# A two-layer hybrid block: the first batch written out ahead of its loop, with the NF4 weights made inside it

## The chip, the cores and the metric

The kernel runs on one core of a Trainium2 chip. The metric is the device time of one execution in microseconds (us); several executions are timed, and their median counts. Lower is better.

## The reference

Input is x, 4 batches of 512 tokens by 512 features. Eight residual blocks follow one another, each on a layernorm of x; the layernorm has no weights.

```python
x = x + attn_a(ln(x))     # causal, 32 heads of 16, rotary
x = x + ffn(ln(x))        # low rank: U1, V1, silu gate, U2, V2
x = x + attn_b(ln(x))     # latent: 12 query and 4 key/value dims
x = x + ffn(ln(x))        # same weights
x = x + ssm(ln(x))        # selective scan, 1024 inner, 16 states
x = x + nf4(ln(x))        # 512x512, 4-bit codes, absmax per 64
x = x + gqa(ln(x))        # causal, 32 heads on 8 key/value groups
x = x + nf4(ln(x))        # same weights
```

The grouped attention reads keys and values of a view in which batches are mixed, so the kernel makes all four batches' keys and values before any batch enters it. The NF4 weights are `NF4[codes] * absmax`, with 16 levels, one of which is zero.

## The kernel before, in words

All engines run their own instruction streams and meet by semaphores. There are two loops over the four batches. A **first pass** does, per batch, attention A, feed-forward 1, latent attention M, feed-forward 2, the scan, the NF4 layer, and the keys and values of the grouped attention, which go to DRAM with x. A **second pass** does, per batch, the grouped attention and the NF4 layer. On SP three iterations of each are a loop and the last is written out; on the other engines all four first passes are a loop, and three of the second passes (lines 1889 to 2078).

Between passes every engine waits in `next_pass` (line 1902) for a go of its own. SP gives the four of them in `end_pass` (line 1786), after the next pass's first layernorm has been copied and the semaphores cleared. Each engine then jumps back to its loop's first instruction.

**Setup.** SP issues every load in one order (`setup_sync`, line 1618): x of batch 0, the NF4 codes and absmax (12 loads), cosines and sines, the latent weights (8 small Wv, Wo, bias, output bias), then some twenty constants from U1 and V1 to A_log; then `load_a_weights` (line 1802), four of 1 MB each, and the wait for them. A layernorm and a weight combination come ahead of the first pass too:

- TensorE (`setup_tensor`, line 1707) combines Wv with Wo and makes a bias row, and waits for VectorE's `bias_made` to reach 2 before it transposes the first layernorm.
- VectorE (`setup_vector`, line 1683) spreads the latent bias, then makes three of the four 128-row chunks of the NF4 weights, then adds the bias row, limits A_log, and negates its exponential (ScalarE, `setup_scalar`). Only then does it turn to the first layernorm.
- GpSimd (`setup_gpsimd`) makes masks, then the fourth chunk.

`dequantize` (line 1598) makes a chunk: per level, a compare-and-scale of the codes into a temporary (L1607) and an addition into the chunk (L1611), 14 pairs and one single one, then a product with absmax (L1614). Every instruction waits for the one before it.

In a **feed-forward** (`feed_tensor`, line 1094, `feed_scalar`, `feed_vector`, line 1147) eleven slices of the inner dimension go through TensorE (gate and up), ScalarE (silu), VectorE (one product, L1152) and TensorE again. GpSimd makes each layernorm's reciprocal deviation (`ln_gpsimd`, L402 and L404), adds bias rows to x, and clears the tables of attention M at the beginning of feed-forward 1 (`latent_gpsimd`). In attention M VectorE takes row maxima (L708) and scales.

Tensors share one arena by address. The codes, absmax and temporaries lie in 20480 to 25600, where attention A has its keys and values, so they must be done ahead of the first pass.

Of the kernel before, what the change touches and what calls it, by code (L numbers as in the profile page):

```python
# [52 lines left out]
class Memory:  # L53


    def __init__(self, nc, ctx):
# [129 lines left out]
        self.alog = a(19588, NM * NS).rearrange("p (m n) -> p m n", m=NM)  # L186
# [53 lines left out]
class Signals:  # L240


    def __init__(self, once, each):
        self.n_consts = 16 * 22
# [572 lines left out]
def project_vector(dve, m, s, a):  # L817
    dve.wait_ge(s.consts_loaded, s.n_consts)
# [328 lines left out]
def feed_vector(dve, m, s, f):  # L1147
# [233 lines left out]
def scan_scalar(act, m, s):  # L1381
    for j in range(NM):
# [215 lines left out]
def dequantize(eng, m, s, c, absmax, loaded, steps, done, tmp, code):  # L1598


    w = m.nf4w[:, c, :]
    eng.wait_ge(loaded, 48)
    n = done
    for v, value in enumerate(NF4):
        if value == 0.0:
            continue
        eng.tensor_scalar(w if v == 0 else tmp, code, float(v), value, ALU.is_equal, ALU.mult).then_inc(steps, 1)  # L1607
        n += 1
        eng.wait_ge(steps, n)
        if v:  # L1610
# [3 lines left out]
    eng.tensor_tensor(w, w, absmax, ALU.mult).then_inc(s.nf4_ready, 1)  # L1614
    return n


def setup_sync(sp, m, s, t):
# [10 lines left out]
    for c in range(NC):  # L1629
        load(m.nf_codes[c], t["codesT"][c * P:(c + 1) * P, :], s.codes_loaded[c])  # L1630
        for z in range(2):
            load(m.nf_absmax[c][64 * z:64 * z + 64, :],
                 t["absmaxT"][2 * c + z:2 * c + z + 1, :].to_broadcast([64, D]), s.codes_loaded[c])
    load(m.cos[:, :], t["cos"])
    load(m.sin[:, :], t["sin"])
# [6 lines left out]
    load(m.bo_row, row(t["bo_lat"]), s.latent_loaded)  # L1642
    load(m.U1[:, :, :], t["U1"].rearrange("(c p) r -> p c r", p=P))
# [23 lines left out]
def setup_gpsimd(pool, m, s):  # L1667
# [12 lines left out]
    dequantize(pool, m, s, 3, m.nf_absmax[3], s.codes_loaded[3], s.nf_steps_gpsimd, 0, m.nf_tmps[1], m.nf_codes[3])  # L1680


def setup_vector(dve, m, s):
    dve.wait_ge(s.latent_loaded, 11 * 16)
# [11 lines left out]
    dve.tensor_scalar(m.A[:, :, :], m.A[:, :, :], -1.0, None, ALU.mult).then_inc(s.bias_made, 1)  # L1696


def setup_scalar(act, m, s):
    act.wait_ge(s.consts_loaded, s.n_consts)  # L1700
    act.wait_ge(s.alog_held, 1)
    act.activation(m.A[:, :, :], m.alog, ACT.Exp).then_inc(s.a_exp, 1)
    act.wait_ge(s.wcomb_made, 1)
    act.activation(m.wcomb[:, :], m.bank[:, 0, :], ACT.Copy).then_inc(s.wcomb_copied, 1)


def setup_tensor(pe, m, s):

    pe.wait_ge(s.ident_made, 5)
    pe.wait_ge(s.latent_loaded, 11 * 16)  # L1710
# [8 lines left out]
    pe.wait_ge(s.bias_made, 2)  # L1719
# [5 lines left out]
def build(nc, t, out):  # L1725
    with ExitStack() as ctx:
# [49 lines left out]

        def clear(sp, semaphores):
# [45 lines left out]
        def first_pass(sp, b, last):  # L1823
# [13 lines left out]
            next_lap(sp, att.values(), LN_A)  # L1837
            latent_sync(sp, m, s, attM)
# [42 lines left out]
        def _(sp):  # L1881
            sp.dma_start(m.next_x, rows_of(t["x"][0])).then_inc(s.next_loaded, 16)
            setup_sync(sp, m, s, t)
            load_a_weights(sp)
# [4 lines left out]
            with sp.Fori(0, B - 1) as b:  # L1889
                first_pass(sp, b, False)  # L1890
# [6 lines left out]
            with sp.Fori(0, B - 1) as b:  # L1897
# [9 lines left out]
        def _(pool):  # L1907
# [3 lines left out]
            with pool.Fori(0, B):  # L1911
# [15 lines left out]
                next_pass(pool, "pool")  # L1927
            grouped_gpsimd(pool, m, s)
# [9 lines left out]
            with pool.Fori(0, B - 1):  # L1938
# [4 lines left out]
        def _(act):  # L1943
# [3 lines left out]
            with act.Fori(0, B):  # L1947
                project_scalar(act, m, s, attA)
                attend_scalar(act, m, attA)
                output_scalar(act, m, attA)  # L1950
# [14 lines left out]

            def second_pass_scalar(last):
# [8 lines left out]
            with act.Fori(0, B - 1):  # L1975
# [4 lines left out]
        def _(dve):  # L1980
# [3 lines left out]
            with dve.Fori(0, B):  # L1984
                project_vector(dve, m, s, attA)
                attend_vector(dve, m, attA)
                residual_vector(dve, m, s, LN_A, attA.out_made, lambda t: t % 2)
                feed_vector(dve, m, s, ff1)
# [4 lines left out]
                feed_vector(dve, m, s, ff2)  # L1993
# [7 lines left out]
                next_pass(dve, "dve")  # L2001

# [14 lines left out]
            with dve.Fori(0, B - 1):  # L2017
# [4 lines left out]
        def _(pe):  # L2022
# [29 lines left out]
            with pe.Fori(0, B):  # L2052
# [14 lines left out]

            def second_pass_tensor(last):
# [8 lines left out]
            with pe.Fori(0, B - 1):  # L2077
# [71 lines left out]
```

## Time and profile before

| what | us |
|---|---|
| median of 3 runs | 3726.6 |
| lowest and highest run | 3721.62 and 3727.51 |
| the profiled execution, its own time | 3718.83 |
| its span, first to last instruction | 3717.1 |

The profile is of one execution. Its page gives busy time per engine, the granted TensorE clock and the chain that ended last; further views give waits, timelines and windows. PE is TensorE, PEld its weight loads, DVE VectorE, ACT ScalarE, POOL GpSimd, SP the engine whose queue issues all loads. A letter q behind an engine means its sequencer, not its arithmetic. `[1.40 <-X]` behind an instruction is the idle time of its engine just before it and what ended it.

### The profile page before, as it was taken

Reading aid. Unit: us, or ns where it says so; the run is one execution under the profiler, and the core shown is the slowest. Engines: PE = TensorE matmul, PEld = TensorE weight load, DVE = VectorE, ACT = ScalarE, POOL = GpSimd, SP = SyncE. Lnnn points to the kernel's source line nnn. Section 1 sums busy time; section 2 is a strip of 40 time slices with the busy share of each in tenths; the row PEclk is TensorE's granted clock in tenths of the full one; section 3 lists DMA queues with packets and bytes.
Section 4 is the critical chain, followed back from the end, with each engine's and each line's share of the span. In section 5 each row is a group of like instructions: output and inputs, shape, how many; then the busy total and the mean of one; then the engine's idle time right before and its main releaser. Section 6 shows DMA issues by size and latency. Waiting matters only on the chain.

```text
span 3717.1 us, 46025 instructions
## 1 busy us (share of the span) xinstructions
PE 3287.8 (88%) x17108; PEld 1661.1 (45%) x17152; DVE 2361.4 (64%) x3121; ACT 1654.3 (45%) x3015; POOL 997.1 (27%) x768
## 2 busy tenths in 40 slices
PE   0897898999978989999789899897898897998999
PEld 0452244664522446645224466452244663444544
DVE  7645548966455489664554896645548975474554
ACT  0343627633436276334362763343627633342523
POOL 5010016840100168401001684010016840101010
PEclk6899999998999999989999999898999998999999
DMA  4220001122200010222000112220001013112020
GB/s 138 81 73 10 1 1 35 35 76 86 73 10 1 1 35 35 76 87 73 10 1 1 35 35 75 87 73 10 2 1 35 34 52 76 43 39 80 11 60 13
DMA packets 138683, 158.13 MB, mean 43 GB/s; under 512 B 49886, under 2 KB 99802, under 8 KB 138330
## 3 DMA queue, kind: packets, MB, share of 16 engines
q1 hardware_dynamic: 138457, 155.09, 13.2%
q8 instruction: 146, 2.39, 0.3%
q14 instruction: 80, 0.65, 0.1%
HBM read 101.43 MB, written 11.27 MB: 30 GB/s over the span
## 4 chain that ended last, share of the span: by engine, by line
PE 72%; DVE 10%; ACT 7%; issue 5%; DMA 4%; SPq 2%; ACTq 0%; DVEq 0%; POOL 0%; another core or an unknown queue 0%; POOLq 0%
PE banks L652 7%; PE banks L635 6%; PE banks L603 6%; PE banks L1335 6%; PE banks L1345 5%; PE banks L1115 4%; DVE row_max L708 3%; PE banks L1263 3%; PE banks L1250 3%; PE banks L956 3%; PE banks L810 3%; DMA arena<-in_wo 3%; PE banks L423 2%; ACT arena L771 2%; PE banks L1105 2%
## 5 line engine op out<-in xcount | busy, mean ns | idle before, releaser
L771 ACT ACTIVATE arena<-banks 128x512 f32<-128x512 f32 (+1 forms) x1216 | 652.4, 576 | 573.1 <-PE banks L638 356.3
L708 DVE TENSOR_REDUCE row_max<-banks 128x1 f32<-128x384 f32 (+4 forms) x960 | 739.8, 793 | 236.2 <-PE banks L606 148.3
L402 POOL TENSOR_SCALAR ln_rstd<-ln_mean_var 128x1 f32<-128x1 f32 x112 | 42.2, 377 | 2110.7 <-DVE ln_mean_var L358 2110.7
L603 PE MATMUL banks<-arena 96*128 96x128 bf16 (+2 forms) x1504 | 466.3, 359 | 104.2 <-DVE arena L1012 39.8
L1497 POOL TENSOR_TENSOR arena<-arena 128x1024 f32<-128x1024 f32 x204 | 477.4, 2360 | 132.9 <-PE banks L1345 93.1
L635 PE MATMUL banks<-arena 128*128 128x512 bf16 (+4 forms) x1524 | 449.8, 335 | 40.0 <-ACT arena L771 21.2
L1453 ACT ACTIVATE banks<-arena,A 128x511 f32<-128x511 f32 x512 | 330.5, 679 | 60.1 <-DVE arena L1552 50.4
L652 PE MATMUL banks<-arena 128*32 128x512 f32 (+3 forms) x3072 | 326.4, 498 | 0.9
L603 PEld LDWEIGHTS banks<-arena 96*128 96x128 bf16 (+1 forms) x1536 | 145.8, 102 | 395.6 <-DVE row_max L708 219.2
L1335 PE MATMUL banks<-arena 128*128 128x128 f32 x2048 | 258.9, 280 | 44.6 <-ACT arena L1435 44.6
L433 ACT ACTIVATE xT<-banks 128x512 f32<-128x512 f32 x144 | 84.9, 597 | 472.7 <-PE banks L414 472.7
L1335 PEld LDWEIGHTS banks<-arena 128*128 128x128 f32 x2048 | 243.0, 193 | 111.7 <-issue 110.6
L635 PEld LDWEIGHTS banks<-arena 98*128 98x128 bf16 (+1 forms) x1536 | 149.2, 99 | 251.2 <-ACT arena L771 153.4
L1552 DVE TENSOR_TENSOR_SCAN banks<-banks,arena 128x1024 f32<-128x1024 f32 x104 | 236.7, 2276 | 0.0
L1552 DVE TENSOR_TENSOR_SCAN arena<-banks,arena 128x1024 f32<-128x1024 f32 x100 | 228.0, 2280 | 10.0 <-ACT banks L1453 10.0
L464 DVE TENSOR_TENSOR x_res<-x_res,banks 128x512 f32<-128x512 f32 x128 | 87.6, 685 | 222.4 <-PE banks L956 92.7
L606 PE MATMUL banks<-maskS,identb 128*128 128x128 bf16 x1024 | 220.3, 240 | 0.0
L638 PE MATMUL banks<-maskT,identb 128*128 128x128 bf16 x1024 | 201.0, 222 | 0.0
L1152 DVE SCALAR_TENSOR_TENSOR arena<-banks,b,arena 128x512 f32<-128x512 f32 (+1 forms) x88 | 66.0, 750 | 210.6 <-PE banks L1115 210.6
L1345 PE MATMUL banks<-arena,ident 128*128 128x512 f32 x416 | 196.5, 595 | 2.5 <-DVE arena L1559 2.5
L414 PE MATMUL banks<-ident,xn 128*128 128x128 f32 x576 | 90.7, 286 | 97.8 <-DVE xn L384 72.2
L1115 PE MATMUL banks<-arena,V 128*128 128x512 f32 (+1 forms) x352 | 164.9, 594 | 5.5 <-ACT arena L1135 5.5
(204 smaller groups left out, 5070.1 us busy)
## 6 DMA issues: line engine op xcount, KB each, us to landing
arena<-arena SPq DMA_DIRECT2D x312, 128.0 KB
arena<-state_rows SPq DMA_DIRECT2D x48, 512.0 KB, 3.8
arena<-in_W_inT SPq DMA_DIRECT2D x8, 2048.0 KB, 11.7
arena<-in_W_outT SPq DMA_DIRECT2D x4, 2048.0 KB, 11.2
arena<-in_x SPq DMA_DIRECT2D x4, 1024.0 KB, 5.9
arena<-in_wq SPq DMA_DIRECT2D x4, 1024.0 KB, 5.6
arena<-in_wk SPq DMA_DIRECT2D x4, 1024.0 KB, 7.8
arena<-in_wv SPq DMA_DIRECT2D x4, 1024.0 KB, 10.1
```

The source lines that it names most:

```text
L603: mm = pe.matmul(bank[:, at], a.q(GRP * hg + g)[0:a.rows[0]][:, qt * P:(qt + 1) * P], a.k(GRP * hg + g)[0:a.rows[0]][:, 0:tile.width], sta ...
L606: mm = pe.matmul(bank[:, at.stop - P:at.stop], m.identb[:, :], m.maskS[:, :], start=False, stop=True)
L635: mm = pe.matmul(m.bank[:, a.second_bank(i), at], a.k(GRP * hg + g)[0:a.rows[1]][:, kt * P:(kt + 1) * P], a.q(GRP * hg + g)[0:a.rows[1]][: ...
L652: mm = pe.matmul(m.bank[32 * g:32 * g + 32, a.value_bank, lo:S], a.v(GRP * hg + g, kt), a.probs[:, (n2 * hg + x) % SLOTS, tile.columns(g)] ...
L708: dve.tensor_reduce(m.mx[:, hg % 2, v:v + a.pair * tile.heads], scores, AX.X, ALU.max).then_inc(a.maxed, 1)
L771: act.activation(a.probs[:, i % SLOTS, tile.all()], m.bank[:, a.second_bank(i), tile.all()], ACT.Exp, scale=a.scale).then_inc(a.exped, 1)
L1115: pe.matmul(m.bank[0:w, 1 + 2 * z + j % 2, :], m.V1[:, z * INTER + j * P:z * INTER + j * P + w], m.pT, start=True, stop=True).then_inc(f.h ...
L1335: mm = pe.matmul(m.bank[:, 6, t * P:(t + 1) * P], m.turned[n % 4][:, t * P:(t + 1) * P], m.diagonals(k)[:, x, t, :], start=False, stop=False)
L1345: mm = pe.matmul(m.bank[:, 6, :], m.ident[:, :], m.unit(u)[:, x, :], start=False, stop=(u % 4 == 3 and x == 1))
L1453: one = act.activation(m.decay(u)[:, x, 1:S], m.dt[:, j, 1:S], ACT.Exp, scale=m.A[:, j, n:n + 1])
L1497: pool.tensor_tensor(m.unit(u), m.xs[:, j, :].unsqueeze(1).to_broadcast([P, 2, S]), m.brep[:, 2 * k:2 * k + 2, :], ALU.mult).then_inc(s.dr ...
L1552: dve.tensor_tensor_scan(m.state(u).rearrange("p j n -> p (j n)"), m.decay(u).rearrange("p j n -> p (j n)"), m.unit(u).rearrange("p j n -> ...
```

## The change

1. **The first batch is written out.** The body of the first pass becomes a function on every engine, called once ahead of a loop over batches 1 to 3 (on SP 1 and 2, the last being written out already). All loops are made with a hint for the jump back.
2. **The NF4 weights are made inside the first batch.** Codes and absmax move to the addresses of attention A's v and output weights, the temporaries to 32384. Their 12 loads are issued by `load_codes` once attention A's residual is done. GpSimd makes three chunks: 8 levels in feed-forward 1, 33 in attention M, 4 in feed-forward 2. VectorE makes the fourth, one pair behind each slice product of both feed-forwards. ScalarE waits for all four at the scan, whose output takes the codes' place.
3. **Loads in order of use.** The latent weights come first, then cosines and sines (their wait moves to that group), the attention weights, then the constants. The wait for constants leaves the setup; the decay rates (A_log) are made after attention A, from an address of their own.

```diff
-        self.nf_codes = [a(20480 + 512 * c, 512).bitcast(I32) for c in range(NC)]
-        self.nf_absmax = [a(22528 + 512 * c, 512) for c in range(NC)]
-        self.nf_tmps = [a(24576 + 512 * c, 512) for c in range(2)]
+        self.nf_codes = [a(4096 + 1024 * c, 512).bitcast(I32) for c in range(NC)]
+        self.nf_absmax = [a(4608 + 1024 * c, 512) for c in range(NC)]
+        self.nf_tmps = [a(32384 + 512 * c, 512) for c in range(2)]
...
-        self.alog = a(19588, NM * NS).rearrange("p (m n) -> p m n", m=NM)
+        self.alog = a(35200, NM * NS).rearrange("p (m n) -> p m n", m=NM)
...
-    dve.wait_ge(s.consts_loaded, s.n_consts)
+    dve.wait_ge(s.latent_loaded, s.n_latent)
...
+def feed_vector(dve, m, s, f, first=0, last=0):
+
+    n = max(2 * first - 1, 0)
     for j in range(NF):
...
+        if 1 <= j <= last - first:
+            n = dequantize(dve, m, s, NC - 1, first + j - 1, first + j, s.nf_steps, n, m.nf_tmps[0])
...
 def scan_scalar(act, m, s):
+    act.wait_ge(s.nf4_ready, NC)
...
+def dequantize(eng, m, s, c, lo, hi, steps, done, tmp):
+
+
+    w, code = m.nf4w[:, c, :], m.nf_codes[c]
     n = done
...
+    if lo == 0:
+        eng.wait_ge(s.codes_loaded[c], 48)
+    for i in range(lo, hi):
+        v, value = VALUES[i]
+        eng.tensor_scalar(tmp if i else w, code, float(v), value, ALU.is_equal, ALU.mult).then_inc(steps, 1)
         n += 1
         eng.wait_ge(steps, n)
...
+def load_codes(sp, m, s, t):
+    for c in range(NC):
+        sp.dma_start(m.nf_codes[c], t["codesT"][c * P:(c + 1) * P, :]).then_inc(s.codes_loaded[c], 16)
+        for z in range(2):
...
+    load(m.cos[:, :], t["cos"], s.latent_loaded)
+    load(m.sin[:, :], t["sin"], s.latent_loaded)
+    load_a_weights(sp)
     load(m.U1[:, :, :], t["U1"].rearrange("(c p) r -> p c r", p=P))
     load(m.V1[:, :], t["V1"])
...
-    n = 0
-    for c in range(3):
-        n = dequantize(dve, m, s, c, m.nf_absmax[c], s.codes_loaded[c], s.nf_steps, n, m.nf_tmps[0], m.nf_codes[c])
     dve.wait_ge(s.latent_bias, 1)
     dve.tensor_tensor(m.bias[:, 1, :], m.bank[:, 1, :], m.bo_row, ALU.add).then_inc(s.bias_made, 1)
 
+
+def decay_rates_vector(dve, m, s):
     dve.wait_ge(s.consts_loaded, s.n_consts)
...
-    pe.wait_ge(s.bias_made, 2)
+    pe.wait_ge(s.bias_made, 1)
...
+        def turns(eng, n, first=0):
+
+            return nc.Fori(first, n, engines=[eng.engine], hint_back_edge=True)
...
             next_lap(sp, att.values(), LN_A)
+            if first:
+                load_codes(sp, m, s, t)
...
-            with sp.Fori(0, B - 1) as b:
+            first_pass(sp, 0, False, True)
+            with turns(sp, B - 1, 1) as b:
...
                 latent_gpsimd(pool, m, s, attM)
+                if first:
+                    dequantize_gpsimd(pool, m, s, 0, 8)
                 ln_gpsimd(pool, m, s, LN_M)
                 add_bias_gpsimd(pool, m, s, LN_M, 1, 1)
+                if first:
+                    dequantize_gpsimd(pool, m, s, 8, 41)
                 ln_gpsimd(pool, m, s, LN_F2)
                 add_bias_gpsimd(pool, m, s, LN_F2, 2, 0)
+                if first:
+                    dequantize_gpsimd(pool, m, s, 41, 3 * len(VALUES))
...
+            first_pass_tensor(True)
+            with turns(pe, B, 1):
+                first_pass_tensor(False)
```

## Rows read from the trace of the kernel before

**Rows 1.** The page, part 4: shares of the chain that ended last, by engine.
```profile
PE 72%; DVE 10%; ACT 7%; issue 5%; DMA 4%; SPq 2%; ACTq 0%; DVEq 0%; POOL 0%; another core or an unknown queue 0%; POOLq 0%
```
**Rows 2.** Waits, 0 to 140 us: who waited for whom, total us, times, longest.
```profile
PE banks L414 <- DVE xn L384: 69.7, 1, 69.7
...
PE banks L1712 <- DMA arena<-in_bo_lat: 22.2, 1, 22.2
```
**Rows 3.** Groups of VectorE, 0 to 104 us: busy us, mean ns, idle us before.
```profile
L1611 DVE TENSOR_TENSOR nf4w<-nf4w,arena 128x512 f32<-128x512 f32 x42 | 33.2, 790 | 1.4
L1607 DVE TENSOR_SCALAR arena<-arena 128x512 f32<-128x512 int32 x42 | 29.2, 696 | 1.4
```
**Rows 4.** Timeline of SP, 0 to 36 us: start, us, queue, line, issue.
```profile
8.49 0.58 SPq L1621 DMA_DIRECT2D cos<-in_cos  x1
...
16.21 7.63 SPq L1621 DMA_DIRECT2D U<-in_U  x2
...
32.74 0.58 SPq L1804 DMA_DIRECT2D arena<-in_wq  x1
```
**Rows 5.** Timeline of all engines, from the bias matmuls to the first projection.
```profile
24.08 5.15 PE L1717 MATMUL banks<-arena 128*128 128x512 f32 x8
...
92.40 0.68 DVE L1691 TENSOR_TENSOR bias_rows<-banks,arena 128x512 f32<-128x512 f32 x1
...
95.08 0.69 DVE L374 BATCH_NORM_STATS2 next_stats<-arena 128x6 f32<-128x512 f32 x1
...
98.94 3.57 PE L414 MATMUL banks<-ident,xn 128*128 128x128 f32 x16 [69.72 <-DVE xn L384]
...
103.91 3.67 PE L798 MATMUL banks<-arena,xT 128*128 128x512 f32 x8 [1.40 <-SPq L1791]
```
**Rows 6.** DMA, 0 to 160 us: GB/s in 40 slices of 4 us.
```profile
GB/s 111 336 265 254 285 390 355 141 131 378 380 181 0 0 0 2 0 0 0 0 0 0 0 0 0 0 228 52 0 0 125 175 170 176 168 170 170 157 172 99
```
**Rows 7.** Timeline of TensorE at the first jump back.
```profile
846.00 5.49 PE L798 MATMUL banks<-arena,xT 128*128 128x512 f32 x8 [5.11 <-issue]
```
**Rows 8.** Windows: us; PE, PEld, DVE, ACT, POOL busy; granted clock, DMA share, GB/s.
```profile
846.00:852.00 6.00, 6.00 (x10) 2.69 (x11) 0.00 (x0) 0.47 (x1) 0.00 (x0) 0.70 0.30 104
...
328.00:456.00 128.00, 111.38 (x569) 32.41 (x580) 84.21 (x106) 73.95 (x137) 0.00 (x0) 0.96 0.00 1
242.00:264.00 22.00, 20.22 (x91) 11.57 (x84) 8.32 (x18) 4.03 (x8) 3.73 (x8) 1.00 0.88 305
```
**Rows 9.** TensorE's jumps of both loops: ns min/median/max, first and last start.
```profile
L2052 PEldq COMPARE_BRANCH  x4: 76/3736/3967, 842.3 to 3075.8; - x4
...
L2077 PEldq COMPARE_BRANCH  x3: 79/3529/3646, 3244.4 to 3562.3; - x3
```
**Rows 10.** Timeline around feed-forward 1 of the first pass, VectorE and GpSimd.
```profile
261.10 0.69 DVE L464 TENSOR_TENSOR x_res<-x_res,banks 128x512 f32<-128x512 f32 x1 [1.81 <-PE banks L956]
...
275.41 0.10 POOL L1036 MEMSET arena<- 128x4 f32 x1
...
277.51 0.75 DVE L1152 SCALAR_TENSOR_TENSOR arena<-banks,b,arena 128x512 f32<-128x512 f32 x1 [1.82 <-PE banks L1115]
...
303.61 0.22 POOL L402 TENSOR_SCALAR ln_rstd<-ln_mean_var 128x1 f32<-128x1 f32 x1 [28.10 <-DVE ln_mean_var L358]
```
**Rows 11.** Timeline of the setup's dequantization on both engines.
```profile
25.57 1.37 DVE L1607 TENSOR_SCALAR arena<-arena 128x512 f32<-128x512 int32 x1
...
26.75 2.13 POOL L1607 TENSOR_SCALAR arena<-arena 128x512 f32<-128x512 int32 x1
...
26.98 0.98 DVE L1611 TENSOR_TENSOR nf4w<-nf4w,arena 128x512 f32<-128x512 f32 x1
...
28.00 0.43 DVE L1607 TENSOR_SCALAR arena<-arena 128x512 f32<-128x512 int32 x1
...
30.36 2.13 POOL L1607 TENSOR_SCALAR arena<-arena 128x512 f32<-128x512 int32 x1
```
**Rows 12.** Timeline of GpSimd after attention M: its idle time before.
```profile
459.86 0.22 POOL L402 TENSOR_SCALAR ln_rstd<-ln_mean_var 128x1 f32<-128x1 f32 x1 [144.01 <-DVE ln_mean_var L358]
```

More of the change, by code:

```diff
@@ L1593, in scan_sync @@
               .then_inc(s.rep_c[k], 16)
-def dequantize(eng, m, s, c, absmax, loaded, steps, done, tmp, code):
-    w = m.nf4w[:, c, :]
-    eng.wait_ge(loaded, 48)
+VALUES = [(v, value) for v, value in enumerate(NF4) if value != 0.0]
+def dequantize(eng, m, s, c, lo, hi, steps, done, tmp):
+    w, code = m.nf4w[:, c, :], m.nf_codes[c]
     n = done
[L1604 to L1607, printed above, removed]
+    if lo == 0:
[3 more added lines that the diff above has]
+        eng.tensor_scalar(tmp if i else w, code, float(v), value, ALU.is_equal, ALU.mult).then_inc(steps, 1)
         n += 1
         eng.wait_ge(steps, n)
-        if v:
+        if i:
             eng.tensor_tensor(w, w, tmp, ALU.add).then_inc(steps, 1)
@@ L1613, in dequantize, with dequantize_gpsimd, setup_sync @@
             eng.wait_ge(steps, n)
-    eng.tensor_tensor(w, w, absmax, ALU.mult).then_inc(s.nf4_ready, 1)
-    return n
-def setup_sync(sp, m, s, t):
+    if hi == len(VALUES):
+        eng.tensor_tensor(w, w, m.nf_absmax[c], ALU.mult).then_inc(s.nf4_ready, 1)
+    return n
+def dequantize_gpsimd(pool, m, s, lo, hi):
+    each = len(VALUES)
+    for c in range(lo // each, (hi + each - 1) // each):
+        first, last = max(lo - each * c, 0), min(hi - each * c, each)
+        done = (2 * each - 1) * c + max(2 * first - 1, 0)
+        dequantize(pool, m, s, c, first, last, s.nf_steps_gpsimd, done, m.nf_tmps[1])
+def load_codes(sp, m, s, t):
+    for c in range(NC):
+        sp.dma_start(m.nf_codes[c], t["codesT"][c * P:(c + 1) * P, :]).then_inc(s.codes_loaded[c], 16)
+        for z in range(2):
+            sp.dma_start(m.nf_absmax[c][64 * z:64 * z + 64, :],
+                         t["absmaxT"][2 * c + z:2 * c + z + 1, :].to_broadcast([64, D]))\
+              .then_inc(s.codes_loaded[c], 16)
+def setup_sync(sp, m, s, t, load_a_weights):
     def load(out, src, signal=None):
@@ L1821, in load_keys_values, with first_pass @@
                                  .rearrange("j p d -> p j d")).then_inc(s.values_loaded, 16)
-        def first_pass(sp, b, last):
+        def first_pass(sp, b, last, first=False):
             sp.wait_ge(s.x_stored, 16)
@@ L1896, in _ @@
             load_keys_values(sp, 0)
-            with sp.Fori(0, B - 1) as b:
+            with turns(sp, B - 1) as b:
                 second_pass(sp, b, False)
@@ L1910, in _, with first_pass_gpsimd @@
             next_pass(pool, "pool")
-            with pool.Fori(0, B):
+            def first_pass_gpsimd(first):
                 project_gpsimd(pool, m, s, attA)
@@ L1927, in _ @@
                 next_pass(pool, "pool")
+            first_pass_gpsimd(True)
+            with turns(pool, B, 1):
+                first_pass_gpsimd(False)
             grouped_gpsimd(pool, m, s)
@@ L1946, in _, with first_pass_scalar @@
             next_pass(act, "act")
-            with act.Fori(0, B):
+            def first_pass_scalar(first):
                 project_scalar(act, m, s, attA)
                 attend_scalar(act, m, attA)
+                if first:
+                    decay_rates_scalar(act, m, s)
                 output_scalar(act, m, attA)
@@ L1964, in _ @@
                 next_pass(act, "act")
+            first_pass_scalar(True)
+            with turns(act, B, 1):
+                first_pass_scalar(False)
             def second_pass_scalar(last):
@@ L1983, in _, with first_pass_vector @@
             next_pass(dve, "dve")
-            with dve.Fori(0, B):
+            def first_pass_vector(first):
                 project_vector(dve, m, s, attA)
                 attend_vector(dve, m, attA)
+                if first:
+                    decay_rates_vector(dve, m, s)
                 residual_vector(dve, m, s, LN_A, attA.out_made, lambda t: t % 2)
-                feed_vector(dve, m, s, ff1)
+                feed_vector(dve, m, s, ff1, 0, 9 if first else 0)
                 residual_vector(dve, m, s, LN_F1, ff1.out_made, lambda t: t % 2, 0, lap=1)
@@ L2001, in _ @@
                 next_pass(dve, "dve")
+            first_pass_vector(True)
+            with turns(dve, B, 1):
+                first_pass_vector(False)
             def second_pass_vector(last):
@@ L2050, in latent_ready, with first_pass_tensor @@
                     pe.wait_ge(s.klat_placed, GRP)
-            with pe.Fori(0, B):
+            def first_pass_tensor(first):
                 project_tensor(pe, m, s, attA)
```

37 lines of the change are left out of this document (14 added, 23 removed).

## The prediction

> **What bounds the kernel now.** I read the page first, then the waits of the setup, then its groups and timelines, then the jumps. The chain of waits is 72% TensorE [rows 1], so time off other engines counts only where TensorE stands still. It does so ahead of the loop: it waits 22.2 us for the last of the latent loads, and 69.7 us for VectorE, ahead of the first layernorm's transposes [rows 2]. VectorE's two big groups there are the NF4 dequantization, 29.2 + 33.2 us in 42 pairs [rows 3]. The loads of the codes stand on the queue before all the others, up to 8.49 us [rows 4]. Attention A begins at 103.91 us [rows 5]. What follows, four first passes and four second ones, the change leaves alone, but for the jumps between them and the work put into the first pass.
>
> The sum is made against the profiled execution: 3717.1 us of span and 1.7 around it. It lies 7.8 us below the median of the runs; I take the difference off that median, 3726.6.
>
> **1. The start.** Two chains meet at the go signal.
>
> The compute chain. The latent weights lose 12 loads and 2.1 MB ahead of them. Ahead of and with them now come x, Wo and three rows of 0.26 MB, 2.9 MB in all; at 0.34 to 0.39 MB per us [rows 6] that is some 8 us, from 2.7 on (0.44 MB came in the first 4), with about 1 us in which the queue runs dry behind x; I allow 2 for the signals: 13.7 us, an estimate. From the latent loads to the end of the bias matmuls it was 22.2 to 29.2 [rows 2, 5]. VectorE's addition (0.7) and the layernorm from 95.08 to the transposes at 98.94 (3.9) follow: 13.7 + 7.0 + 0.7 + 3.9 = 25.3. Transposes and copies up to the first projection took 5.0 (98.94 to 103.91 [rows 5]): 30.3.
>
> The queue's chain. SP gives the go, and must first issue every load. The second of the two U2 loads stood until V1, ahead of it, was through: the two issues took 7.63 us, to 23.9 [rows 4]. The issues behind it, to 32.7, are 8.9 us. Now 4.19 MB of attention weights stand ahead of V1 in place of 2.10 MB of codes: 11.1 us at 0.379 MB per us (36 to 44 us) against 8.1 at 0.26 (8 to 16 us) [rows 6], 3 us more, and the 1 us of dry queue. 23.9 + 4 + 8.9 = 36.8; go and first matmul some 0.5 later, 37.3. That is later than 30.3: **the wait that takes VectorE's place is all engines behind SP's issues.** The gain is 103.9 - 37.3 = 66.6. By then TensorE has stood idle some 7 us. After its idle 5.11 us at 846 the first eight matmuls took 5.49 us [rows 7], at a granted clock of 0.70 over 6 us, between its levels of 1.2 and 2.4 GHz [rows 8]; at 103.91 they took 3.67 [rows 5]. So 1.8 is given back. **Term 1: -64.8**, between -73 (SP not held, start at 30.3 and warm) and -62 (held 3 us longer).
>
> **2. The jumps.** TensorE's jump took 3.74 us in the median of four in the first loop and 3.53 of three in the second; the shortest, 0.08, are those that fall through [rows 9]. Five are taken. The first batch written out removes one: its gap of 5.11 falls to the 1.40 that is there without a jump (98.94 + 3.57 to 103.91 [rows 5]), 3.7; of the 1.8 of cold start I take half, since that gap of 1.40 slowed nothing, but less dense work stands ahead of it here: 4.6. Four stay and are announced. No row has an announced jump; the ends are the one that falls through, 0.08, and a taken one. I take 0.3, near the first, since a target named early need not be waited for; that is a guess with no row behind it. Each gives 3.4 + 0.9 = 4.3. The other engines' jumps lie beside TensorE's first matmuls. **Term 2: -4.6 - 17.2 = -21.8**, between -4.6 (announcing does nothing) and -26.
>
> **3. The work put into the first pass.** Feed-forward 1: a step of VectorE is 0.75 us busy and 1.82 idle, 2.57 [rows 10], and TensorE sets that pace. The added pair takes 1.49 + 0.07 in the mean of the setup [rows 3], and 1.37 + 0.98 + 0.05 = 2.40 where GpSimd is in its way [rows 11]. Over nine steps the excess is nothing by the first and 9 x 0.58 = 5.2 by the second; in feed-forward 2, where GpSimd works beside five of VectorE's steps, 2.9. I take 2.5 for both: the mean has GpSimd as dense, but only every second pair met it.
>
> GpSimd makes eight values there: 2.1 for the first, 7 x 3.61 for the rest (26.75 to 30.36 [rows 11]), from 275.5 to 302.9. It is next wanted at 303.61 [rows 10]: nothing, with 0.7 us to spare; without that cover each us is a us of TensorE. The 12 loads of the codes are issued when attention A's residual is done, near 261.8 [rows 10]; the scan's weights before them have moved by then (305 GB/s over 242 to 264 [rows 8]). The issues take 7.2 us as in the setup [rows 4] and some 6 to land, so VectorE's chunk, the last, is there at 275; its first pair is due at 275.7: nothing, or 1 to 2 us in which the gating product behind it waits. SP has nothing else to issue until attention M's keys.
>
> Attention M: 33 values are 31 x 3.61 + 6.8 = 119 us in GpSimd's gap of 144 [rows 12]: hidden; the last four, in feed-forward 2, end before ScalarE's new wait at the scan. VectorE is busy 84.2 of 128 us there, TensorE 111.4 [rows 8]. Had each value cost VectorE what two pairs lost in the setup (1.37 - 0.43 and 0.98 - 0.69, 1.2 us [rows 11]), that would be 40 us, most of it in VectorE's 44 idle ones. I take 2, for the few short operations on TensorE's way; between 0 and 10. The decay rates, three small operations between attention A and its output, lie beside TensorE's transposes: 0.3. **Term 3: +4.8**, between 0 and 18.
>
> The operation at 25.57 took 1.37 us, but the one at 28.00 took 0.43 within GpSimd's instruction from 26.75 to 28.88 [rows 11]. The Trainium skill, SBUF — State Buffer, Who interferes with whom, has a rule against this change: a tensor_scalar of VectorE, or a tensor_tensor with both inputs in SBUF, and GpSimd's reads exclude one another for a whole instruction; a reduction never contends. By that rule term 3 would be some 35; the row at 28.00 speaks against it, the one at 25.57 for it.
>
> **Sum:** -64.8 - 21.8 + 4.8 = -81.8; 3726.6 - 81.8 = **3645**.
>
> **Rivals.** *Announcing does nothing*: four jumps keep their 3.5 to 4.0 us. For it: no row shows one helped, and the five alike in length point to a fetch that begins only at the jump. 3645 + 17 = 3662. Chance 0.21. The Trainium skill, Runtime: NRT & Kernel Launch, Instruction fetch mechanics, says that a taken branch to a place outside the fetched window waits for its fetch, and tells of no announcement; strictly taken it is this rival.
>
> *SP is not held at U2*: start at 30.3, 3645 - 7 = 3638. For it: no row shows how much the queue takes before SP is held, and 0.39 MB per us was reached. Against it: V1 must move before U2 in both orders. Chance 0.09.
>
> *VectorE is shut out by GpSimd*: each operation of an added pair waits a whole GpSimd instruction, together 3.4 us. A step is 0.75 + 1.1 + 3.4 = 5.3, 2.7 over TensorE's; in 13 steps 35 us: 3645 - 2.5 + 35 = 3678. Against it: 3.61 us of GpSimd hold two VectorE pairs [rows 11]. Chance 0.08. This is the rule of the Trainium skill's SBUF page taken strictly.
>
> *Slower*: the same in attention M. VectorE has 106 operations there [rows 8]. If each waited half a GpSimd pair, 1.8 us, that is 191, less 44 of idle time: +147, 3645 - 2 + 147 = 3790. It decides from (82 + 44) / 106 = 1.2 us of waiting each. Against it: the setup's operations, with both sides in SBUF, lost 0.3 each (1.2 over four); 64 of these are reductions that read PSUM and write two columns. Chance 0.02.
>
> The forecast keeps 0.60.
>
> **Numbers.** The range takes in announcing without effect, with some of term 3, and the faster start: 3631 to 3668. 0.2% is 7.5 us, about what a measurement of this kernel can tell from no change. All cases but the last are faster by over 40 us: faster 0.97, same 0.01, slower 0.02.
>
> **What would show it.** Term 1: TensorE's first projection matmul near 37 us, the wait ahead of it on SP, SP's last load issued near 36; wrong below 33 or above 42. Term 2: TensorE's four taken jumps below 0.5 us, its gaps between passes near 1.7. Term 3: the first pass, 742 us from projection to projection today [rows 5, 7], no more than 5 us longer before the jump's gain; GpSimd's layernorm after feed-forward 1 not late; VectorE's added pairs at 1.5 to 2.4 us. I am wrong if the first pass grows by over 15 us, or if announced jumps still take 3.5.

## The result, and the profile after

The changed kernel takes 3641.2 us (median of four runs, 3635.2 to 3645.7), against 3725.9 for the kernel before (four runs): a ratio of 0.9773, 95% interval 0.9761 to 0.9784, or 84.8 us less. The forecast was 3645, the range 3631 to 3668. The profiled execution's own time is 3640.08, its span 3638.3, 78.8 less than that of before. All lines below are of this execution; line numbers are those of the changed kernel, up to some 70 higher.

The page, part 4, the chain that ended last: TensorE's share has risen from 72 to 74%, VectorE's fallen from 10 to 8 [rows 1].

```profile
PE 74%; DVE 8%; ACT 7%; issue 5%; DMA 4%; SPq 2%; ACTq 0%; POOL 0%; DVEq 0%; POOLq 0%
```

The waits from 0 to 45 us: who waited for whom, total us, times, longest.

```profile
PE banks L1736 <- DMA sin<-in_sin: 13.6, 1, 13.6
...
PE banks L799 <- SPq L1819: 6.7, 1, 6.7
...
PE banks L415 <- DVE xn L385: 4.5, 1, 4.5
```

They answer to [rows 2]. TensorE's 69.7 us behind VectorE are down to 4.5, and the latent loads are there at 13.6 instead of 22.2. Ahead of the first projection (L799) a new wait stands, 6.7 us for SP's go (L1819).

The timeline of SP, 0 to 36 us (start, us, queue, line, issue), shows what held the go; it answers to [rows 4].

```profile
9.94 3.01 SPq L1832 DMA_DIRECT2D arena<-in_wo  x1
12.99 2.52 SPq L1649 DMA_DIRECT2D U<-in_U  x1
15.55 2.54 SPq L1649 DMA_DIRECT2D V<-in_V  x1
18.14 7.31 SPq L1649 DMA_DIRECT2D U<-in_U  x2
...
34.13 0.57 SPq L1649 DMA_DIRECT2D arena<-in_A_log  x1
```

Most issues of the setup take 0.3 to 0.8 us. The four rows for wo, U1, V1 and U2 take 2.5 to 7.3: SP is held there, until 25.45. Then 9.25 us of further issues follow, the last ends at 34.70, the go comes, and TensorE begins.

The timeline of TensorE (start, us, line, tiles, count; in brackets its idle time before and what ended it): the last setup work, and the first eight matmuls of the four batches.

```profile
13.56 1.94 PE L1736 MATMUL banks<-arena 128*32 128x512 f32 x8 [13.56 <-DMA sin<-in_sin]
...
25.48 3.35 PE L415 MATMUL banks<-ident,xn 128*128 128x128 f32 x16 [4.51 <-DVE xn L385]
...
35.55 5.72 PE L799 MATMUL banks<-arena,xT 128*128 128x512 f32 x8 [6.73 <-SPq L1819]
...
775.04 3.69 PE L799 MATMUL banks<-arena,xT 128*128 128x512 f32 x8 [1.49 <-SPq L1819]
...
1513.79 5.39 PE L799 MATMUL banks<-arena,xT 128*128 128x512 f32 x8 [2.04 <-SPq L1819]
...
2255.72 6.67 PE L799 MATMUL banks<-arena,xT 128*128 128x512 f32 x8 [2.63 <-issue]
```

The first projection is at 35.55 instead of 103.91 [rows 5]. The first edge has no jump any more: pause 1.49, matmuls at full pace, where before the pause was 5.11 and they took 5.49 [rows 7]. At the two announced edges the pause has shrunk to 2.04 and 2.63, but the matmuls behind it still take 5.39 and 6.67. Windows over 6 us from two of those edges, over attention M of batches 1 and 2, and over feed-forward 1 of the same two batches give the clock (columns as in [rows 8]):

```profile
775.00:781.00 6.00, 5.96 (x14) 2.77 (x15) 0.00 (x0) 0.60 (x1) 2.53 (x3) 1.00 0.58 178
1513.70:1519.70 6.00, 5.91 (x10) 2.60 (x11) 0.00 (x0) 0.48 (x1) 2.27 (x3) 0.72 0.59 191
...
261.30:388.50 127.20, 114.90 (x565) 32.27 (x574) 85.88 (x104) 73.87 (x136) 93.25 (x59) 0.92 0.00 1
998.30:1125.20 126.90, 115.09 (x565) 32.36 (x574) 84.09 (x104) 73.86 (x136) 0.00 (x0) 0.92 0.01 1
198.95:245.68 46.73, 42.21 (x131) 20.27 (x131) 29.35 (x44) 12.42 (x18) 40.56 (x34) 1.00 0.09 25
936.16:982.83 46.67, 42.19 (x130) 20.26 (x131) 16.11 (x27) 12.42 (x18) 14.93 (x19) 1.00 0.00 0
```

The last four rows are the cost of the NF4 weights. In attention M GpSimd is busy 93 us in batch 1 and not at all in batch 2, and the stage takes 127.2 and 126.9 us. In feed-forward 1 VectorE has 13.2 us more to do, GpSimd 25.6 more, and the stage is 0.06 us longer.

TensorE's jumps of both loops (ns min/median/max, first and last start); the shortest of each is the one that falls through, as in [rows 9].

```profile
L2121 PEldq BRANCH_PREFETCH_HINT  x3: 31/35/41, 774.9 to 2255.6; - x3
...
L2121 PEldq COMPARE_BRANCH  x3: 88/480/1082, 1513.2 to 2996.3; - x3
...
L2133 PEldq BRANCH_PREFETCH_HINT  x3: 31/31/35, 2996.5 to 3323.3; - x3
...
L2133 PEldq COMPARE_BRANCH  x3: 88/463/464, 3166.0 to 3479.8; - x3
```

The announcement is an instruction of its own at the head of each pass, some 740 us ahead of its jump in the first loop (774.9 to 1513.2) and 170 in the second. Taken jumps went from 3.5 to 4.0 us to 0.46 to 1.08.

Starts and lengths of the parts by TensorE's instructions, in us, from the two profiled executions (from first matmul to first matmul):

| part | before | after | difference |
|---|---|---|---|
| first projection starts at | 103.91 | 35.55 | -68.4 |
| batch 1, first pass | 742.1 | 739.5 | -2.6 |
| batch 2 | 744.4 | 738.7 | -5.7 |
| batch 3 | 744.3 | 741.9 | -2.4 |
| batch 4 | 741.3 | 740.9 | -0.4 |
| four second passes, to the last NF4 matmul | 635.5 | 636.0 | +0.5 |

Two of the second passes end in a jump that is 3 us shorter; that they gained nothing is taken up below.

### The profile page after: what moved, and what is told of

It reads as the page before. It is cut to its first block, busy times and chain, and to the rows that moved or that the text cites. A ratio compares the mean times of both kernels' runs of the same rounds, so it can differ in the third digit from the quotient of the medians.

```text
span 3638.3 us, 46029 instructions
## 1 busy us (share of the span) xinstructions
PE 3296.9 (91%) x17108; PEld 1661.9 (46%) x17152; DVE 2321.1 (64%) x3061; ACT 1654.6 (45%) x3015; POOL 1094.1 (30%) x828
## 3 DMA queue, kind: packets, MB, share of 16 engines
q1 hardware_dynamic: 138457, 155.09, 13.6%
## 4 chain that ended last, share of the span: by engine, by line
PE 74%; DVE 8%; ACT 7%; issue 5%; DMA 4%; SPq 2%; ACTq 0%; POOL 0%; DVEq 0%; POOLq 0%
PE banks L653 8%; PE banks L636 7%; PE banks L604 6%; PE banks L1340 6%; PE banks L1350 5%; PE banks L1116 4%; DVE row_max L709 4%; DMA arena<-in_wo 3%; PE banks L1268 3%; PE banks L1255 3%; PE banks L957 3%; PE banks L811 3%; ACT arena L772 2%; PE banks L424 2%; PE banks L1106 2%
## 5 line engine op out<-in xcount | busy, mean ns | idle before, releaser
L709 DVE TENSOR_REDUCE row_max<-banks 128x1 f32<-128x384 f32 (+4 forms) x960 | 739.5, 792 | 234.8 <-PE banks L607 146.9
L604 PE MATMUL banks<-arena 96*128 96x128 bf16 (+2 forms) x1504 | 474.7, 365 | 99.0 <-DVE arena L1013 40.0
L1441 ACT ACTIVATE arena<-banks 128x512 f32<-128x512 f32 x256 | 137.3, 587 | 32.5 <-PE banks L1330 31.3
```

The costliest lines, as they stand in the source:

```text
L604: mm = pe.matmul(bank[:, at], a.q(GRP * hg + g)[0:a.rows[0]][:, qt * P:(qt + 1) * P], a.k(GRP * hg + g)[0:a.rows[0]][:, 0:tile.width], sta ...
L709: dve.tensor_reduce(m.mx[:, hg % 2, v:v + a.pair * tile.heads], scores, AX.X, ALU.max).then_inc(a.maxed, 1)
```

## The experiments

Each ratio is against runs of the kernel before on the same chip in the same session.

**Jumps not announced.** The changed kernel without the hint.

```diff
-            return nc.Fori(first, n, engines=[eng.engine], hint_back_edge=True)
+            return nc.Fori(first, n, engines=[eng.engine])
```

> The changed kernel with plain loops, nothing announced. Theory (announcing saves the fetch at TensorE's jump): its four taken jumps go back from 0.46 to 1.08 us to 3.5 to 4.0, about 3.1 each, 12 in all: median near 3653, gaps between passes near 5. Rival (the gaps are set by the go, the jump only fills them): gaps stay near 2, no difference beyond 3 us.

Measured: 3654.8 us (3649.4 to 3655.5), ratio 0.9818 (0.9802 to 0.9834). That is 13.6 above the changed kernel's median, and 17 by the two ratios, since the kernel before took 3 us less when it was timed beside this one (3722.7). TensorE's jumps of the first loop and the second edge:

```profile
L2121 PEldq COMPARE_BRANCH  x3: 79/3610/3749, 1516.9 to 3004.4; - x3
```
```profile
1520.61 5.47 PE L799 MATMUL banks<-arena,xT 128*128 128x512 f32 x8 [5.08 <-issue]
```

The pause is 5.08 in place of 2.04, the matmuls behind it take 5.47 in place of 5.39. The four pauses are 12.0 us longer together, as expected. So the announcement is worth the pause, some 3 us per jump, and here nothing for what follows it.

**The hint alone.** The kernel before, with nothing changed but the loops.

```diff
-            with pe.Fori(0, B):
+            with nc.Fori(0, B, engines=[pe.engine], hint_back_edge=True):
```

(the same for the other engines' loops)

> The kernel before with its loops announced and nothing else. Theory: all five taken jumps of TensorE fall to about 0.6 us, 3.1 each: 15 to 16 us off, median near 3710, ratio 0.996. Rival (the announcement needs the first batch written out, or its gain is lost to colder starts): under 5 us off.

Measured: 3707.0 us (3702.0 to 3709.4), ratio 0.9957 (0.9943 to 0.9972), 15.7 less than the kernel before. Jumps, and the first edge, which was [rows 7]:

```profile
L2052 PEldq COMPARE_BRANCH  x4: 88/348/386, 842.4 to 3060.7; - x4
```
```profile
842.96 5.14 PE L798 MATMUL banks<-arena,xT 128*128 128x512 f32 x8 [1.96 <-SPq L1791]
```

This pause loses 5.11 - 1.96 = 3.15; the five lose 3.0 to 3.5 each, 16.3 together: the whole of it. The two runs together take the rival that announcing does nothing off the table, with the hint on and off in either kernel. The Trainium skill, Runtime: NRT & Kernel Launch, Instruction fetch mechanics, which tells of a fetch that a taken branch waits for, fits the 3.5 to 4.0 us of the plain jumps; of an announced one it says nothing, and the rows stand alone.

**Attention weights behind the constants.** In the setup the four weight loads go from ahead of U1 to the end.

```diff
-    load_a_weights(sp)
     load(m.U1[:, :, :], t["U1"].rearrange("(c p) r -> p c r", p=P))
...
     assert 16 * count[0] == s.n_consts, count
+    load_a_weights(sp)
```

> The changed kernel with attention A's weights loaded behind the constants, as before, instead of ahead of them. Theory (the whole queue must be through before the go, in whatever order, now that the codes are gone from it): the first projection at 36 to 38 us against 35.6. Rival (the order of these loads made the early start): first projection past 42 us.

Measured, in one run: 3640.6. From the timelines of SP and TensorE:

```profile
9.31 5.63 SPq L1649 DMA_DIRECT2D U<-in_U  x2
...
25.90 1.42 SPq L1832 DMA_DIRECT2D arena<-in_wo  x1
...
38.69 0.37 SPq L1853 DMA_DIRECT2D x_res<-in_x  x1
```
```profile
38.78 6.09 PE L799 MATMUL banks<-arena,xT 128*128 128x512 f32 x8 [9.64 <-SPq L1819]
```

SP had issued everything at 27.3, 7.4 us earlier than in the changed kernel, and yet the projection is 3.2 us later: now the weights themselves land last, at 38.18. That is 0.8 past the theory's range and far from the rival's 42: it is not the order that made the early start. The order of use is worth 3.2 us at the start; the total, a single execution, does not show them.

**Constants behind the go.** The twenty constant loads are issued in the first pass, ahead of the transfers of the stacked keys.

```diff
             clear(sp, [s.x_stored, s.kv_stored])
+            if first:
+                load_constants(sp, m, s, t)
             project_sync(sp, m, attA)
```

> The changed kernel with the twenty constants issued after the first go, just ahead of attention A's own transfers, U2 last. Theory (SP's issues hold the go): the go follows the layernorm's copies, first projection near 30.3 us, 5 us earlier, and 5 us off the time, since the constants have 160 us until feed-forward 1. Rival (the bus or the keys' transfers bind): the 5 us come back as TensorE's wait for the stacked keys at attention A, whose transfers stand behind the constants.

Measured: 3635.5 us (3632.4 to 3639.4), ratio 0.9763 (0.9746 to 0.9779). That interval overlaps the changed kernel's, so the total says nothing; the stages do. From the timelines of TensorE and SP:

```profile
30.14 3.69 PE L799 MATMUL banks<-arena,xT 128*128 128x512 f32 x8 [1.30 <-SPq L1829]
...
90.70 0.61 PE L636 MATMUL banks<-arena 98*128 98x512 bf16 x1 [2.63 <-DMA arena<-max_rows]
```
```profile
44.05 1.26 SPq L1671 DMA_DIRECT2D U<-in_U  x2
45.35 0.80 SPq L870 DMA_DIRECT2D arena<-arena  x1
```

The projection is at 30.14, where the prediction's compute chain had put it (30.3): SP's issues made the changed kernel start at 35.55. The constants, issued from 30.5 to 45.3, have moved ahead of the first transfer of the projected keys (45.35). Attention A took 103.1 us instead of 97.7, with a wait of 2.63 for the rows of maxima, and feed-forward 1 began only 2.0 us earlier (196.91 against 198.95).

**Constants spread over attention A.** As before, but four loads behind each head group's rows of maxima, after the stacked keys.

```diff
-def attend_sync(sp, m, a, rows):
+def attend_sync(sp, m, a, rows, between=None):
     for hg in range(NG):
...
+        if between:
+            between(hg)
```

> As with the constants behind the go, but four of them behind the rows of maxima of each head group of attention A, and not ahead of the transfers of the stacked keys. My theory is that those 15 us of issuing held back the stacked keys (they ended at 83.6 instead of 86.8 us, for a projection that began 5.4 us earlier), so that attention A grew from 97.7 to 103.1 us. With nothing ahead of them the whole start is kept: projection near 30.1, attention A back at 97 to 99 us, the first feed-forward stage at 192.5 to 195 instead of 196.9 and 199.0, and a time of 3631 to 3635. Rival, that attention A was longer for another reason than the constants ahead of the keys, such as the earlier projection meeting transfers still under way: attention A stays at 102 to 103 us, and the time at 3635 to 3638. A second way to miss: constants behind one head group's rows hold up the next group's.

Measured: 3633.7 us (3631.2 to 3644.4), ratio 0.9775 (0.9754 to 0.9796), again within the changed kernel's interval. SP's timeline of this kernel, the 48 transfers of stacked keys and queries:

```profile
45.05 34.83 SPq L881 DMA_DIRECT2D arena<-arena  x48
```

They end at 79.88; with the constants ahead of them they ended 3.7 later, at 83.58, as that kernel's timeline of SP shows:

```profile
46.20 37.38 SPq L879 DMA_DIRECT2D arena<-arena  x48
```

Projection at 29.49, attention A 99.8 us, feed-forward 1 at 194.17. So 4.8 of the 6.1 us at the start reach the feed-forward, where 2.0 did with the constants in the way. Attention A stays 2.1 us longer than in the changed kernel, 0.8 past the expected range. No run ties that to the constants or to the rival: in the run without announcements, whose first batch is the changed kernel's, it takes 100.2, and in the last run below, with the constants spread likewise, 98.0.

**Two pairs per slice.** VectorE's whole chunk in feed-forward 1, two pairs behind a product.

```diff
-        if 1 <= j <= last - first:
-            n = dequantize(dve, m, s, NC - 1, first + j - 1, first + j, s.nf_steps, n, m.nf_tmps[0])
+        if 1 <= j <= (last - first + 1) // 2:
+            n = dequantize(dve, m, s, NC - 1, first + 2 * (j - 1), min(first + 2 * j, len(VALUES)), s.nf_steps, n, m.nf_tmps[0])
```

> VectorE makes all 15 values of its chunk in the first feed-forward, two pairs behind each of its 8 first products in place of one, and none in the second. My theory is that the pairs cost nothing in the changed kernel because a product (0.75 us) and one pair (1.1 to 3.1 us, with GpSimd at work on its own chunks) fit into the 2.57 us that TensorE takes for a slice, give or take what the two buffers even out. Two pairs then make 3.0 to 6.0 us per slice, 0.4 to 3.4 us too long, 8 times: the first feed-forward stage grows by 3 to 25 us (middle 12), and the second stays as it is. Rival, that VectorE has room to spare there and that several slices of delay are taken up by the buffers: under 2 us. Rival, that GpSimd shuts VectorE out: a pair would take two of GpSimd's own instructions, 3.4 us, and the stage would grow by over 30 us.

Measured, in one run: the stage takes 54.11 us in place of 46.73, +7.4; feed-forward 2 stays at 46.58. In the waits from 200 to 256 us a line has appeared that the changed kernel doesn't have:

```profile
PE banks L1106 <- DVE arena L1155: 5.8, 5, 1.6
```

Once VectorE's steps are longer than TensorE's pace, TensorE waits for them. The growth lies between the two rivals (under 2, over 30) and below the middle of the expected range. The whole execution took 3640.2, no more than the changed kernel: its second passes were 7.2 us shorter (628.8 against 636.0), on the same instructions. Windows over the second passes, first of the changed kernel, then of this one:

```profile
2996.60:3632.70 636.10, 586.93 (x4016) 300.65 (x4016) 336.15 (x659) 245.88 (x460) 67.10 (x91) 0.92 0.17 44
```
```profile
3004.00:3632.80 628.80, 579.80 (x4016) 295.25 (x4016) 337.08 (x659) 245.17 (x460) 66.58 (x91) 0.93 0.17 45
```

TensorE is busy 7.1 us less in the same 4016 matmuls, at a granted clock of 0.93 in place of 0.92. A total of one execution therefore can't tell 7 us in this kernel; a stage can, where its clock is the same.

**Idle matmuls at the edges.** 24 small matmuls into a free bank in the setup, 8 at the end of each pass.

```diff
             ln_tensor(pe, m, s, 1)
+            for _ in range(3):
+                idle(pe, m, 5)
             next_pass(pe, "pe")
...
                 kv_tensor(pe, m, s, wgkv)
+                idle(pe, m, 5)
                 next_pass(pe, "pe")
```

> TensorE gets idle matmuls at the edges of the batches: 24 small ones ahead of the first go and 8 at the end of every pass, where it otherwise stands still for 2 to 7 us. My theory is that the first 8 matmuls of a pass take 5.4 to 5.7 us instead of 3.7 because TensorE stood still for over 2 us before them (after 1.5 us they took 3.69), so that the announced jumps did not bring the second half of the gain that I had counted for the cold start. Then the first matmuls fall to about 3.7 behind the announced jumps and in the first batch: 1.8 us at four to five edges, and perhaps as much in the second passes, 6 to 14 us in all, a time of 3627 to 3635. Rival, that the slow start has another reason (weights or data that arrive late): no change, 3640, or a few us longer where the idle matmuls hold up the go.

Measured: 3632.6 us (3632.2 to 3636.5), ratio 0.9765 (0.9749 to 0.9781): within the time expected, but not told apart from the changed kernel. The edge that took 5.39:

```profile
1514.13 3.69 PE L799 MATMUL banks<-arena,xT 128*128 128x512 f32 x8 [0.16 <-issue]
```

All four projections now take 41.3 us, where they took 43.3, 41.3, 43.0 and 44.3. The data came as before, so late data or weights, the rival, are not the reason for the slow matmuls; with work in the pause they are gone. What it brings is less sure. In batch 1 the 2.0 us are gone again further on: attention A takes 0.95 us more and its output 1.23 more, and feed-forward 1 begins at 199.01 against 198.95. The output's window in the changed kernel and in this one:

```profile
176.50:199.00 22.50, 21.51 (x97) 13.09 (x97) 8.46 (x18) 4.87 (x9) 6.03 (x10) 1.00 0.95 337
```
```profile
175.30:199.00 23.70, 22.94 (x96) 14.17 (x96) 8.49 (x19) 5.08 (x9) 5.97 (x10) 0.93 0.88 312
```

The clock was granted in full there before and at 0.93 now. Whether the idle matmuls cause that is not shown: without any, the kernel without announcements has the output at 23.60 in batch 1, and the last run below, with them, at 22.40.

**The first layernorm ahead of the latent product**, on the kernel with the spread constants.

```diff
-            setup_tensor(pe, m, s)
+            pe.wait_ge(s.ident_made, 5)
             ln_tensor(pe, m, s, 1)
+            setup_tensor(pe, m, s)
```

(ScalarE's and VectorE's parts likewise)

> As with the constants spread over attention A, and the first layer norm ahead of the latent product in the setup on TensorE, VectorE and ScalarE. My theory is that the go is then held by the landing of attention A's weights (the last, issued at 9.65 us, lands 14.7 us later, at 24.4) and no longer by the norm (last copy near 28.8): projection at 25 to 26 us in place of 29.5, slow at first since TensorE stands still ahead of it (43 us in place of 41.3), the first feed-forward at 190 to 193 instead of 194.2, and a time of 3628 to 3632, 1 to 4 us below the run with the constants spread. Rival, that the norm needs the latent product's loads anyway or that the stacked keys and weights then meet: projection at 28 or later, no gain.

Measured: 3631.3 us (3622.5 to 3635.8), ratio 0.9755 (0.974 to 0.977). TensorE:

```profile
24.91 5.79 PE L801 MATMUL banks<-arena,xT 128*128 128x512 f32 x8 [5.43 <-SPq L1831]
```

The last of attention A's weights landed at 24.19, and SP's go came right behind it, as expected. The projection is 4.6 us earlier than with the constants spread alone, 10.6 earlier than in the changed kernel; feed-forward 1 begins at 190.57, 8.4 earlier. The total is within the time expected, but its interval overlaps those of the kernel with the constants spread and of the changed kernel.

**All of it together**: spread constants, layernorm first, idle matmuls (16 in the setup).

> All of it together: constants spread over attention A, the first layer norm ahead of the latent product, and idle matmuls at the end of every pass and 16 in the setup. By the single runs: 7.5 us from the constants, 1 to 4 from the norm, and 4 to 9 from the idle matmuls (8.6 alone, of which the second passes gave 3.6, which differ by as much between kernels that are equal there): 3622 to 3630. Rival, that the gains of the idle matmuls and of the earlier start are the same one, because attention A gives back what the clock gains ahead of it: 3629 to 3634.

Measured: 3620.6 us (five runs, 3617.1 to 3621.5), ratio 0.9719 (0.9706 to 0.9732). This interval lies clear of the changed kernel's (0.9761 to 0.9784): 20.6 us below its median, 1.4 below the time expected and far from the rival's. TensorE's first projection:

```profile
25.16 3.70 PE L801 MATMUL banks<-arena,xT 128*128 128x512 f32 x8 [1.92 <-SPq L1831]
```

Feed-forward 1 begins at 186.82, 12.1 us earlier than in the changed kernel; the first projections of batches 2, 3 and 4 begin 12.0, 11.8 and 15.4 us earlier, the second passes 17.0. So some 12 of the 19.5 us between the two spans are the start, 5 the edges to batches 3 and 4 and what follows them, and 2.5 fall into the second passes, where kernels differ by more.

## Why the prediction was right, and where it was not

The time and the mechanism were right; two of the three terms were mis-sized, and the errors cancelled.

| term | predicted | from the two profiles |
|---|---|---|
| 1, start | -64.8 | -68.4 + 2.0 (colder first projection) = -66.3 |
| 2, jumps | -21.8 | five pauses -15.7, projections of batches 2 to 4 -0.3: -16.0 |
| 3, NF4 in the first pass | +4.8 | feed-forwards +0.05, attention M +0.9, less the +0.7 that batch 2 has without them: about +0.3 |
| sum | -81.8 | -82.0 |

The five pauses are read off the stage that ends in each (keys and values 15.12, 15.34 and 15.44 us to 11.51, 12.05 and 12.65; the NF4 layer of two second passes 21.23 and 21.34 to 18.31 and 18.24). The sum meets the forecast to 0.2 by luck. The profiled executions differ by 78.8 and the medians by 84.8; single executions of either kernel lie several us apart. What the 78.8 lacks lies in the second passes: TensorE was busy 582 us in them before and 587 after, on the same matmuls, which took back the 6.0 that their two shorter jumps gave.

**Term 1.** Right in what takes VectorE's place: all engines wait for SP's issues, not for the layernorm. With the constants behind the go the compute chain showed itself, 30.14 measured and 30.3 worked out; its latent loads landed at 13.50, predicted 13.7. The step that was off is the hold at U2: it was to end at 27.9 (23.9 + 4) and ended at 25.45. The 4.19 MB of weights ahead of V1 cost 1.6 us, not 4. The issues behind it took 9.25 where 8.9 stood, and go and first matmul 0.85 where 0.5 did. The cold first matmuls were sized 1.8 and took 2.05 (5.72 against 3.67). No run moves the NF4 weights and leaves the order of the loads, so what each of the two gives is read from the waits, not tried apart.

**Term 2.** The removed jump gave 3.6 of pause and 1.8 of pace, 5.4, where 4.6 stood. The announced jumps failed in two steps. "I take 0.3" for an announced jump: in the kernel before with the hint alone they take 0.34 to 0.39, in the changed kernel 0.46 to 1.08, so 3 us of pause went and not 3.4. And "of the 1.8 of cold start I take half" was wrong: behind pauses of 2.04 and 2.63 the matmuls took 5.39 and 6.67, and the projections of batches 3 and 4 were 0.1 and 1.4 us longer than before. 4.3 for each announced jump should have been 3.0. Half is wrong also as a picture: the first matmuls behind an edge are either slow (5.1 to 6.8 us) or at full pace (3.7). Of 15 announced edges of the first loop, in the seven kernels without idle matmuls, 4 were at full pace.

**Term 3.** The excess per slice was added up step by step: 2.5 us in the feed-forwards. Of that 0.05 came. VectorE's pairs took 1.1 to 2.5 us, where 1.5 to 2.4 was said. Its timeline in feed-forward 1:

```profile
214.86 0.75 DVE L1155 SCALAR_TENSOR_TENSOR arena<-banks,b,arena 128x512 f32<-128x512 f32 x1 [0.23 <-PE banks L1116]
215.53 1.50 DVE L1616 TENSOR_SCALAR arena<-arena 128x512 f32<-128x512 int32 x1
217.06 0.98 DVE L1620 TENSOR_TENSOR nf4w<-nf4w,arena 128x512 f32<-128x512 f32 x1
218.08 0.75 DVE L1155 SCALAR_TENSOR_TENSOR arena<-banks,b,arena 128x512 f32<-128x512 f32 x1
...
220.87 0.75 DVE L1155 SCALAR_TENSOR_TENSOR arena<-banks,b,arena 128x512 f32<-128x512 f32 x1
...
222.72 0.75 DVE L1155 SCALAR_TENSOR_TENSOR arena<-banks,b,arena 128x512 f32<-128x512 f32 x1
```

Products start 3.22, 2.79 and 1.85 us apart where TensorE's pace is 2.57: a slice that runs over is made good by the next, out of the buffers between the engines. The eight pairs of this stage took 1.7 us in the mean, with the product under 2.5 per slice: below the pace, though single slices were above it. Two pairs per slice bring the mean above it, and there the stage grew (+7.4).

GpSimd's eight values were done at 234.54 and its layernorm was wanted at 235.88 by VectorE's statistics: 1.3 us to spare, predicted 0.7. The codes, issued from 194.1 to 201.0, were there by 207.74, when GpSimd had cleared its tables and VectorE's first pair was due. The four chunks were ready at 426.2, 23 us ahead of the scan. In attention M 2 us had been allowed for, of which at most 0.9 came: the stage went from 126.3 to 127.2 in batch 1 and from 126.2 to 126.9 in batch 2, which has no NF4 work, as its granted clock went from 0.97 to 0.92 in both.

**The rivals.** That announcing does nothing fell with two runs. That SP is not held at U2 fell with the timeline, though the hold was shorter than I had it. That VectorE is shut out by GpSimd, in the feed-forwards or in attention M, fell with the stages: 0.05 and 0.9 us where 35 and 147 were the prices.

## What to carry to other kernels

Work ahead of a first pass that needs one engine for long belongs into the stages where that engine has time over, a piece per step and just under the step's pace; price it by the mean against the pace, not by the worst piece. Once it is gone, look at what gives the go: here it was the issuing of loads that nobody needed yet, and moving those only pays if they don't queue ahead of the next transfers on the critical path. Announce every jump back, and keep TensorE at something through the pause that is left, but read the gain by stages: in this kernel a total of one execution wanders by 7 us.

## What the runs showed of the hardware

- **An announced taken jump** took TensorE 0.34 to 1.20 us over all these runs against 3.5 to 4.0 unannounced, with the announcement 170 to 740 us ahead. Not quite nothing: one that falls through takes 0.09.
- **The pause doesn't decide the pace behind it, nor does the code ahead of it.** In the changed kernel the first matmuls took 3.69 us after a pause of 1.49 and 5.39 after 2.04. Behind the same transposes other kernels have it the other way round: the edge to batch 3 of the kernel with the layernorm first, and the edge to batch 2 of the one with two pairs per slice.

```profile
1505.08 3.69 PE L801 MATMUL banks<-arena,xT 128*128 128x512 f32 x8 [2.03 <-SPq L1831]
```
```profile
784.17 5.39 PE L799 MATMUL banks<-arena,xT 128*128 128x512 f32 x8 [1.49 <-SPq L1819]
```

  Over 6 us from there the granted clock was 1.00 in the first and 0.72 in the second, so it is the clock that differs. What decides it is open. With idle matmuls ahead of them, all eight first projections of the two kernels that have these began at full pace (3.60 to 3.70), behind pauses of 0 to 1.92.
- **VectorE waits for one kind of GpSimd instruction and hardly for the other.** GpSimd's timeline in feed-forward 1 of batch 1:

```profile
210.06 1.93 POOL L1616 TENSOR_SCALAR arena<-arena 128x512 f32<-128x512 int32 x1
212.07 1.27 POOL L1620 TENSOR_TENSOR nf4w<-nf4w,arena 128x512 f32<-128x512 f32 x1
213.43 1.98 POOL L1616 TENSOR_SCALAR arena<-arena 128x512 f32<-128x512 int32 x1
215.48 1.26 POOL L1620 TENSOR_TENSOR nf4w<-nf4w,arena 128x512 f32<-128x512 f32 x1
```

  In VectorE's timeline of the same stretch, its pair at 210.38 and 210.98 took 0.57 and 0.69 us, whole within GpSimd's tensor_scalar of 210.06 to 211.99. Its tensor_scalar at 215.53 took 1.50 and ended at 217.03, 0.29 after the end of GpSimd's tensor_tensor (215.48 to 216.74); the other long ones, 1.64 at 219.20 and 1.65 at 226.42, end 0.56 and 0.55 after a tensor_tensor of GpSimd's (218.89 to 220.28, 226.12 to 227.52). The Trainium skill, SBUF — State Buffer, Who interferes with whom, has the two engines exclude one another for a whole instruction, by the operands of VectorE's; the trace agrees for GpSimd's instruction with two inputs and not for the one with a single input, beside which a VectorE operation with two inputs in SBUF (210.98) ran undisturbed. The setup of the kernel before has the same pattern twelve times: a tensor_scalar of 1.37 us that ends 0.3 after GpSimd's tensor_tensor, and one of 0.43 within GpSimd's tensor_scalar. One exception stands in both traces: VectorE's tensor_tensor took 0.98 in place of 0.69 where it began 0.23 after GpSimd's tensor_scalar. This is read from traces and was not tried by itself.
- **How long an issue of SP is held depends on what stands ahead of it.** With the 4 MB of weights ahead, the issues of wo, U1, V1 and U2 took 3.0, 2.5, 2.5 and 7.3 us; with the weights behind them U1 and V1 took 0.45 and 0.87, and U2 still 5.6.
